# Expert rows with the inner index on partitions, routing one pair further ahead

## The chip, the cores and the metric

One core of one Trainium2 chip. The metric is the device time of one execution in microseconds, the median of the runs made. Engines: TensorE (PE; its weight loads are PEld), VectorE (DVE), ScalarE (ACT), GpSimd (POOL), and SyncE (SP), which here only issues DMAs.

## The reference, cut to what matters

The input is 8 sequences of 512 tokens with 128 features, fp32. Four layers follow each other, each with a residual and a layer norm: a gated delta-rule attention with causal filters, a small mixture of experts over whole sequences, a sliding-window attention with a memory MLP that takes one gradient step, and a mixture of experts over single tokens. The change lies in the last one:

```python
logits = jnp.einsum('bsd,ed->bse', tgt, Wr) + br          # E = 8 experts
top_v, top_i = jax.lax.top_k(logits, 2)                   # two of them per token
top_w = jax.nn.softmax(top_v, axis=-1)
h = jax.nn.relu(jnp.einsum('bsd,efd->bsef', tgt, W1) + b1)   # 128 -> 512
o = jnp.einsum('bsef,edf->bsed', h, W2) + b2                 # 512 -> 128
tgt2 = jnp.einsum('bsed,bse->bsd', o, router_w)
return _layer_norm(tgt + tgt2, gamma, beta)
```

and in the last step of the layer ahead of it: after one gradient step on a two-layer MLP (all tokens together), each token passes through the updated MLP, two sigmoid gates merge its result with the attention's, and a layer norm follows.

## The kernel before, in words

**Stages.** The batch is worked in four pairs of sequences, 1,024 tokens each (`NT` = 8 blocks of 128 tokens). Steps 0 to 4 run the first three layers up to the gradients, and keep what the last stage needs in DRAM. From about 1116 us the last stage runs: weights updated by the gradient step; the expert weights `w1n`, `w2n` (8 experts each, 128 x 512) turned by TensorE, four 128 x 128 turns each, and copied from PSUM by VectorE (even ones) and ScalarE (odd ones) into `w1e` and `w2e` (lines 2549 to 2561, 1161 to 1164, 1794 to 1797).

**Preparing a pair.** In this order, across the engines: `memory_z` (8 matmuls of 512 columns, bias and silu on ScalarE as `memory_hidden`), `gate` 0, `memory_answer` (8 matmuls), `memory_out`, `gate` 1 (each gate a tanh of 128 x 1024 on ScalarE), `merge`, `turn_merged`, `third_sum`, `norm_stats`, `root`, `norm_apply` (the normalised rows `x3`), `turn_x3`, `x3_transposed`, `route` (logits on TensorE, top two on VectorE with one exponential on ScalarE), `rank` and `place`. `place` gives each token a slot per expert, rounded up to tiles of 128 rows, so a pair has `MT` = 23 tiles of rows that belong to one expert each, and writes per tile the offset of its expert's weights into a table (`tab_pe`, `tab_dve`).

**Moving rows.** GpSimd scatters the rows of `x3` by 16 indirect DMAs to `xs_d` in DRAM (line 535); SyncE fetches them as tiles, in three chunks (line 2689). Results go back the same way: `give` stores three chunks to `os_d` (line 2694), GpSimd gathers them by 16 indirect DMAs (line 544) and `fourth_sum` on VectorE adds the two, weighted.

**A tile.** At the start of a pair TensorE and VectorE each read the 23 offsets of their table into registers (`value_load`, lines 2586 and 1368). Then per tile j: `x_turn` transposes the rows (TensorE, bank 0), `x_turned` copies them (ScalarE); `hidden` is one matmul with the rows stationary and 512 weight columns moving; `with_bias` adds the bias, broadcast to all partitions (VectorE, line 1313); `h_turn` turns the result, four transposes (line 2536); ScalarE's `hidden` applies the relu over 512 columns (line 1791); `answer` is four matmuls that add up, the hidden rows stationary (line 2545); `answered` adds the second bias (VectorE, line 1321). `answer` runs one tile behind `h_turn`.

**Order.** Each engine runs its own list, written out by hand, and waits on semaphores. In the tile loop of pair k all work of pair k+1's preparation and of pair k-1's end stands at fixed j: on TensorE memory_z at j = 0 to 2, the gates at 3 and 7, the answers at 4 and 5, route at 15, rank at 17; on VectorE place at 18. GpSimd's list is scatter(0), then per pair gather(k-1), scatter(k+1).

## Time and profile before

| | us |
|---|---|
| median of three runs | 1632.49 (1627.05 to 1634.01) |
| the profiled execution | 1626.97 |
| its span, first to last instruction | 1625.2 |
| PE busy in it | 1154.7 (71%) |
| DVE busy | 817.7 (50%) |
| ACT busy | 512.9 (32%) |
| POOL busy | 211.6 (13%) |

PE is busy for 81.9 of the 89.3 us of pair 0's tiles, and for none of the 16.8 us behind them. The granted clock is given as a share of 2.4 GHz: 1.00 is that, 0.50 is 1.2 GHz, between them a stretch had both. Line numbers are those of the kernel before; a line is where an instruction is issued, often in a helper called from elsewhere. Fp32 matmuls stand as two instructions each. Rows of the timeline join neighbours of the same line.

### The profile page before, as it was taken

To read this page: it belongs to the slowest core of one execution; us is meant where nothing else is said; L and a number is where in the kernel's file an instruction comes from. 1 tells how busy PE (TensorE), PEld (TensorE's weight loads), DVE (VectorE), ACT (ScalarE), POOL (GpSimd) and SP (SyncE) were. 2 spreads that over 40 slices of the span, in tenths; PEclk is the share of its full clock that TensorE was granted. 3 is DMA by queue.
4 is the path that set the end of the run, shared out by engine and by line. 5 is a ranking of instruction groups with operands and counts; after the bars stand their busy time and mean duration, and the time that the engine had idled before them with its cause. 6 is when DMAs were issued, how large, how long until landed. Compare 5 with 4: busy or idle time off the path is not lost. (4 is left out here: it accounts for less than half of the span.)

```text
span 1625.2 us, 30504 instructions
## 1 busy us (share of the span) xinstructions
PE 1154.7 (71%) x12569; PEld 708.0 (44%) x12569; DVE 817.7 (50%) x1901; ACT 512.9 (32%) x747; POOL 211.6 (13%) x273
## 2 busy tenths in 40 slices
PE   1695647879858869868779766678439678598580
PEld 1334424465424465434365344424216546366460
DVE  2473256851776841766841853244404428348264
ACT  0332235233345333345334332222113233243130
POOL 4000010000220000310000310011030340611603
PEclk8686668978988978878989976798769889799795
DMA  4210002000002000002000040001121121301311
GB/s 100 65 34 4 2 13 55 28 3 15 1 13 55 27 4 15 0 13 56 27 4 15 1 148 27 14 0 65 39 63 49 48 70 62 106 22 30 111 43 37
DMA packets 61008, 60.38 MB, mean 37 GB/s; under 512 B 12112, under 2 KB 47752, under 8 KB 60808
## 3 DMA queue, kind: packets, MB, share of 16 engines
q1 hardware_dynamic: 56776, 50.04, 10.6%
q0 software_dynamic: 4096, 8.40, 1.7%
q8 instruction: 102, 1.67, 0.4%
q14 instruction: 34, 0.28, 0.1%
HBM read 30.92 MB, written 21.63 MB: 32 GB/s over the span
## 5 line engine op out<-in xcount | busy, mean ns | idle before, releaser
L1313 DVE TENSOR_TENSOR middle<-PS,b_rep 128x512 f32<-128x512 f32 x92 | 63.4, 689 | 132.3 <-PE PS L2527 131.9
L481 POOL TENSOR_TENSOR dzsum<-dzsum,front 128x512 f32<-128x512 f32 x32 | 50.3, 1573 | 566.3 <-DVE front L994 566.3
L1959 PE MATMUL PS<-middle,late_host 128*32 128x512 f32 x960 | 107.8, 601 | 6.2 <-ACT middle L1486 4.2
L2527 PE MATMUL PS<-middle 128*128 x184 | 104.2, 650 | 0.0
L2545 PE MATMUL PS<-middle,hT 128*128 x736 | 99.4, 280 | 0.0
L2545 PEld LDWEIGHTS PS<-middle,hT 128*128 128x128 f32 x736 | 91.5, 195 | 0.3
L1791 ACT ACTIVATE hT<-PS 128x512 f32<-128x512 f32 x92 | 54.6, 594 | 111.7 <-PE PS L2536 111.6
L2520 PE MATMUL PS<-ident,middle 128*128 128x128 f32 x92 | 27.7, 301 | 79.4 <-DMA middle<-xs_d 77.9
L535 POOL DMA_INDIRECT xs_d<-front,idx x48 | 46.3, 964 | 226.4 <-DVEq L1292 212.7
L1908 PE MATMUL PS<-middle 32*32 32x64 f32 (+1 forms) x3072 | 48.1, 221 | 35.8 <-issue 35.8
L2536 PEld LDWEIGHTS PS<-ident,middle 128*128 128x128 f32 x368 | 46.5, 146 | 53.2 <-issue 40.0
L544 POOL DMA_INDIRECT middle<-os_d,idx x64 | 60.5, 946 | 65.1 <-DMA os_d<-middle 45.7
L2235 PE MATMUL PS<-w,front 128*128 128x512 f32 x64 | 39.6, 704 | 40.3 <-DVE front L994 40.3
L1784 ACT ACTIVATE middle<-PS 128x128 f32<-128x128 f32 x92 | 25.4, 276 | 124.2 <-PE PS L2520 124.2
L1321 DVE TENSOR_TENSOR middle<-PS,b_rep 128x128 f32<-128x128 f32 x92 | 26.2, 285 | 75.1 <-PE PS L2545 74.8
L1959 PEld LDWEIGHTS PS<-middle,late_host 128*32 128x32 f32 x960 | 31.4, 110 | 73.7 <-issue 68.3
L2536 PE MATMUL PS<-ident,middle 128*128 128x128 f32 x368 | 57.2, 279 | 8.4 <-ACT hT L1791 5.7
L1908 PEld LDWEIGHTS PS<-middle 32*32 32x32 f32 x3072 | 44.5, 117 | 40.1 <-issue 39.8
L1622 ACT ACTIVATE front<-front 128x512 f32<-128x512 f32 x32 | 20.2, 631 | 121.1 <-DVE front L966 121.0
L2183 PE MATMUL PS<-ident,front 128*128 128x128 f32 x128 | 28.7, 417 | 35.1 <-ACT front L1592 35.1
L2520 PEld LDWEIGHTS PS<-ident,middle 128*128 128x128 f32 x92 | 14.2, 154 | 83.3 <-DMA middle<-xs_d 78.6
L1480 ACT ACTIVATE middle<-PS 128x512 f32<-128x512 f32 x32 | 19.1, 598 | 94.9 <-PE PS L1959 94.9
(450 smaller groups left out, 2550.6 us busy)
## 6 DMA issues: line engine op xcount, KB each, us to landing
middle<-v_pad SPq DMA_DIRECT2D x64, 135.0 KB, 3.0
xs_d<-_attn_hidden_states_dram SPq DMA_DIRECT2D x2, 1472.0 KB, 8.9
middle<-xs_d SPq DMA_DIRECT2D x4, 576.0 KB, 6.9
os_d<-middle SPq DMA_DIRECT2D x4, 576.0 KB, 3.6
x_tc<-_attn_hidden_states_dram SPq DMA_DIRECT2D x4, 512.0 KB, 4.0
x_d<-front SPq DMA_DIRECT2D x4, 512.0 KB, 2.9
x2T_d<-xe SPq DMA_DIRECT2D x4, 512.0 KB, 3.7
swaT_d<-front SPq DMA_DIRECT2D x4, 512.0 KB, 2.9
```

What stands on the lines that cost most here:

```text
L481: pool.tensor_tensor(dzsum[:, :], dzsum[:, :], dz[:, t % 2, :], ALU.add).then_inc(s("dzsum"), 1)
L535: pool.indirect_dma_start(xs_d[k % 2], bass.IndirectOffsetOnAxis(idx[:, k % 2, a, t:t + 1], 0), x3[k % len(x3)][:, t * D:(t + 1) * D], Non ...
L544: pool.indirect_dma_start(got[:, a, t * D:(t + 1) * D], None, os_d[k % 2], bass.IndirectOffsetOnAxis(idx[:, k % 2, a, t:t + 1], 0)).then_i ...
L1313: dve.tensor_tensor(h_tok[:, g % 2, :], banks(1 + g % 2), b_rep[:, :, :].rearrange("p e c -> p (e c)")[:, bass.ds(at, FH)], ALU.add)\
L1791: act.activation(hT[g % 2][:, :], banks(3), ACT.Relu).then_inc(s2("hT"), 1)
L1908: mm = pe.matmul(at[r], lhs[r], rhs[r], **kw)
L1959: mm = pe.matmul(banks(bank)[DH * c:DH * c + DH], tap_w[:, c, FIRQ[k] + q, :], vs[:, c, b, at:at + L], start=(q == 0), stop=(4 * q + 3 == k))
L2235: pe.matmul(banks(7), eT[:, b, c * P:(c + 1) * P], w2[:, :], start=True, stop=True).then_inc(s("da"), 1)
L2520: pe.transpose(banks(0)[:, 0:P], xs[:, j, :], ident[:, :]).then_inc(s2("x_turn"), 1)
L2527: pe.matmul(banks(1 + g % 2), xt[:, g % 2, :], w1e.rearrange("p e f -> p (e f)")[:, bass.ds(at, FH)], start=True, stop=True).then_inc(s2(" ...
L2536: mm = pe.transpose(banks(3)[:, m * P:(m + 1) * P], h_tok[:, g % 2, m * P:(m + 1) * P], ident[:, :])
L2545: mm = pe.matmul(banks(6 + g % 2)[:, 0:D], hT[g % 2][:, m * P:(m + 1) * P], w2e.rearrange("p e f -> p (e f)")[:, bass.ds(at + m * P, D)], ...
```

## The change

Four things. The hidden layer is computed with the inner index on partitions: the weights are stationary, taken 128 columns at a time from a buffer with a fixed address (`w1s`, two halves), into which VectorE copies the tile's 512 weight columns; the turned rows move. The bias `b1t` is a column per partition then, and goes into ScalarE's relu, four of them of 128 columns; the broadcast b1 and `h_turn` are gone. Second, preparation runs one pair further ahead: pair 1 up to its normalised rows before the first tile, pair k+2 in the loop of pair k; `route`, `rank` and `place` of pair k+1 come at j = 0 to 3 of pair k. Third, the turns of the expert weights are spread between the steps of pair 0's preparation. Fourth, `answer(j)` moves into turn j of the loop; SyncE fetches the next pair's chunks within a pair; stores are counted by chunk; ScalarE reads a table of its own.

Shortened, the core of the diff:

```diff
-            def with_bias(k, j, at):
+            def weights(k, j, at):
                 g = MT * k + j
-                dve.wait_ge(s2("h"), g + 1)
                 if g >= 2:
-                    dve.wait_ge(s2("h_turned"), g - 1)
-                dve.tensor_tensor(h_tok[:, g % 2, :], banks(1 + g % 2), b_rep[...][:, bass.ds(at, FH)], ALU.add)\
-                    .then_inc(s2("h_tok"), 1)
+                    dve.wait_ge(s2("h"), g - 1)
+                dve.tensor_copy(w1s[:, g % 2, :], w1e.rearrange("p e f -> p (e f)")[:, bass.ds(at, FH)]).then_inc(s2("w1s"), 1)
...
+            experts(0)
+            experts(2)
             merge(0, 0)
+            experts(4)
+            experts(6)
             merge(0, 1)
+            experts(8)
             third_sum(0)
             norm_stats("x3", 0, 0, x3[0], every)
+            experts(10)
             norm_apply("x3", 0, 0, x3[0], x3[0], every)
+            experts(12)
+            experts(14)
             route(0)
             place(0)
+            merge(1, 0)
+            merge(1, 1)
+            third_sum(1)
+            norm_stats("x3", 0, 1, x3[1], every)
+            norm_apply("x3", 0, 1, x3[1], x3[1], every)
...
+                nxt, far, prev = k + 1, k + 2, k - 1
+                dve.wait_ge(s2("tables"), 3 * (k + 1))
+                at = [dve.value_load(tab_dve[0:1, k % 2, j:j + 1], min_val=0, max_val=(E - 1) * FH) for j in range(MT)]
+                weights(k, 0, at[0])
+                weights(k, 1, at[1])
+                for j in range(MT):
+                    if nxt < PAIRS:
+                        if j == 1:
+                            route(nxt)
+                        if j == 3:
+                            place(nxt)
+                    if far < PAIRS:
+                        if j == 7:
+                            merge(far, 0)
+                        if j == 11:
+                            merge(far, 1)
+                        if j == 18:
+                            third_sum(far)
...
+                    answered(k, j, at[j])
+                    if j + 2 < MT:
+                        weights(k, j + 2, at[j + 2])
...
@@ ScalarE @@
+            def hidden(k, j, at):
                 g = MT * k + j
-                act.wait_ge(s2("h_turned"), g + 1)
+                act.wait_ge(s2("h"), g + 1)
                 if g >= 2:
                     act.wait_ge(s2("o"), g - 1)
-                act.activation(hT[g % 2][:, :], banks(3), ACT.Relu).then_inc(s2("hT"), 1)
+                for m in range(4):
+                    act.activation(hT[g % 2][:, m * P:(m + 1) * P], banks(1 + g % 2)[:, m * P:(m + 1) * P], ACT.Relu,
+                                   bias=b1t[:, :, :].rearrange("p e m -> p (e m)")[:, bass.ds(at + m, 1)]).then_inc(s2("hT"), 1)
...
+                act.wait_ge(s2("tables"), 3 * (k + 1))
+                at = [act.value_load(tab_act[0:1, k % 2, j:j + 1], min_val=0, max_val=(E - 1) * 4) for j in range(MT)]
...
+                        if j == 1:
+                            route_exp(nxt)
+                        if j in (3, 4, 5):
+                            for n in ((0, 1, 2), (3, 4, 5), (6, 7))[j - 3]:
+                                memory_hidden(far, n)
+                        if j == 6:
+                            gate(far, 0)
+                        if j == 9:
+                            memory_out(far)
+                        if j == 10:
+                            gate(far, 1)
+                        if j == 19:
+                            root("x3", 0, far)
+                        if j == 22:
+                            x3_transposed(far)
+                        if j == 12:
+                            root("yn", 1, prev)
                         if j == 18:
                             root("x4", 1, prev)
+                    hidden(k, j, at[j])
...
@@ TensorE @@
+            def hidden(k, j):
                 g = MT * k + j
                 pe.wait_ge(s2("xt"), g + 1)
                 if g >= 2:
-                    pe.wait_ge(s2("h_tok"), g - 1)
-                pe.matmul(banks(1 + g % 2), xt[:, g % 2, :], w1e[...][:, bass.ds(at, FH)], start=True, stop=True).then_inc(s2("h"), 1)
+                    pe.wait_ge(s2("hT"), 4 * (g - 1))
+                pe.wait_ge(s2("w1s"), g + 1)
+                for m in range(4):
+                    mm = pe.matmul(banks(1 + g % 2)[:, m * P:(m + 1) * P], w1s[:, g % 2, m * P:(m + 1) * P], xt[:, g % 3, :], start=True, stop=True)
+                mm.then_inc(s2("h"), 1)
...
+                for j in range(MT):
                     if j + 2 < MT:
                         x_turn(k, j + 2)
                     if j + 1 < MT:
+                        hidden(k, j + 1)
+                    if nxt < PAIRS:
+                        if j == 0:
+                            route(nxt)
+                        if j == 2:
+                            rank(nxt)
...
+                        if j in (7, 8):
+                            for n in range(4 * (j - 7), 4 * (j - 6)):
+                                memory_answer(far, n)
+                        if j == 13:
+                            turn_merged(far)
+                        if j == 22:
+                            turn_x3(far)
+                    answer(k, j, at[j])
...
@@ SyncE @@
             for k in range(PAIRS):
                 if k + 2 < PAIRS:
                     take(k + 2)
+                give(k, 0)
                 give(k, 1)
+                if k + 1 < PAIRS:
+                    fetch(k + 1, 0)
+                    fetch(k + 1, 1)
                 if k:
                     store(k - 1)
                 give(k, 2)
+                if k + 1 < PAIRS:
+                    fetch(k + 1, 2)
```

## Rows read from the trace of the kernel before

**Rows 1.** The page of the kernel before, its first line.

```profile
span 1625.2 us, 30504 instructions
```

**Rows 2.** Timeline: first hidden and last answered of pairs (start, us, line, idle before).

```profile
1203.71 0.51 PEld L2527 LDWEIGHTS PS<-middle 128*128 128x128 f32 x2
...
1292.01 0.29 DVE L1321 TENSOR_TENSOR middle<-PS,b_rep 128x128 f32<-128x128 f32 x1 [0.73 <-PE PS L2545]
...
1504.64 0.29 DVE L1321 TENSOR_TENSOR middle<-PS,b_rep 128x128 f32<-128x128 f32 x1 [0.81 <-PE PS L2545]
...
1521.76 0.50 PEld L2527 LDWEIGHTS PS<-middle 128*128 128x128 f32 x2
...
1577.29 0.29 DVE L1321 TENSOR_TENSOR middle<-PS,b_rep 128x128 f32<-128x128 f32 x1 [0.74 <-PE PS L2545]
```

**Rows 3.** Timeline: two tiles of pair 3, and its last ones.

```profile
1559.85 0.97 PEld L2545 LDWEIGHTS PS<-middle,hT 128*128 128x128 f32 x8
...
1560.74 0.14 PEld L2520 LDWEIGHTS PS<-ident,middle 128*128 128x128 f32 x1
...
1561.16 0.28 ACT L1784 ACTIVATE middle<-PS 128x128 f32<-128x128 f32 x1 [0.41 <-PE PS L2520]
...
1562.15 0.97 PEld L2545 LDWEIGHTS PS<-middle,hT 128*128 128x128 f32 x8
...
1574.95 2.01 PEld L2545 LDWEIGHTS PS<-middle,hT 128*128 128x128 f32 x16
...
1576.26 0.29 DVE L1321 TENSOR_TENSOR middle<-PS,b_rep 128x128 f32<-128x128 f32 x1 [1.11 <-PE PS L2545]
```

**Rows 4.** Lines 630 and 1164 (copies; ns min/median/max), and two neighbours on VectorE.

```profile
L630 DVE COPY dzsum<-middle x1: 418/418/418, 56.4 to 56.4; 64x512 f32<-64x512 f32 x1
...
L1164 DVE COPY middle<-PS x8: 680/692/692, 1120.7 to 1133.0; 128x512 f32<-128x512 f32 x8
...
1356.72 0.26 DVE L1321 TENSOR_TENSOR middle<-PS,b_rep 128x128 f32<-128x128 f32 x1
...
1356.89 0.68 DVE L1313 TENSOR_TENSOR middle<-PS,b_rep 128x512 f32<-128x512 f32 x1
```

**Rows 5.** Lines 1757 (with a bias column, from 1200 us) and 1791 (without).

```profile
L1757 ACT ACTIVATE front<-PS,b1c x24: 687/687/687, 1209.2 to 1431.5; 128x512 f32<-128x512 f32 x24
...
L1791 ACT ACTIVATE hT<-PS x92: 576/597/598, 1211.7 to 1575.3; 128x512 f32<-128x512 f32 x92
```

**Rows 6.** Timeline: routing and placing pair 0 on VectorE, first and last instructions.

```profile
1168.58 0.23 DVE L1219 TENSOR_TENSOR late_host<-PS,late_host 128x64 f32<-128x64 f32 x1 [6.75 <-PE PS L2500]
...
1174.36 0.23 DVE L1253 TENSOR_TENSOR late_host<-late_host 128x64 f32<-128x64 f32 x1
...
1179.10 0.21 DVE L1306 TENSOR_REDUCE late_host<-late_host 128x8 f32<-128x64 f32 x1
```

**Rows 7.** Timeline: a memory_z of pair 1 and its silu.

```profile
1214.15 0.30 PEld L2453 LDWEIGHTS PS<-middle,w1T 128*128 128x128 f32 x2 [0.75 <-ACT front L1757]
...
1215.31 0.69 ACT L1757 ACTIVATE front<-PS,b1c 128x512 f32<-128x512 f32 x1 [0.36 <-PE PS L2453]
```

**Rows 8.** Lines 2586 and 1368, register loads, of pair 3, then of pair 0.

```profile
L2586 PEldq TENSOR_LOAD <-tab_pe x23: 293/301/873, 1503.8 to 1519.3; - x23
...
L1368 DVEq TENSOR_LOAD <-tab_dve x23: 298/304/900, 1504.7 to 1519.7; - x23
...
L1368 DVEq TENSOR_LOAD <-tab_dve x23: 297/301/558, 1179.2 to 1193.3; - x23
```

**Rows 9.** Timeline: pair 0's answers, and its rows normalised.

```profile
1136.56 7.13 PE L2461 MATMUL PS<-front,w2T 128*128 128x512 f32 x16 [0.56 <-DVE w2T L1166]
...
1159.69 2.14 DVE L1200 TENSOR_SCALAR front<-front,late_host 128x128 f32<-128x128 f32 x8
```

**Rows 10.** Busy time and granted clock of two stretches (the windows' columns as printed).

```profile
core 0: us, PE busy (x) PEld busy (x) DVE busy (x) ACT busy (x) POOL busy (x), PEclk, DMA share, GB/s
...
1089.00:1094.00 5.00, 5.00 (x8) 1.73 (x6) 0.73 (x2) 0.00 (x1) 0.98 (x1) 0.66 0.00 0
...
1099.00:1104.00 5.00, 3.03 (x7) 0.96 (x7) 2.67 (x4) 1.15 (x2) 0.55 (x1) 0.94 0.00 0
```

More of the change, by code:

```diff
@@ L296, in program @@
         slot = part("late", "slot", 2, NT)
-        w_ab = part("late", "w_ab", 2, 2 * NT).rearrange("p k (a t) -> p k a t", a=2)
+        w_ab = part("late", "w_ab", PAIRS, 2 * NT).rearrange("p k (a t) -> p k a t", a=2)
         stat6 = part("late", "stat6", 2, NT * 6).rearrange("p n (t s) -> p n t s", s=6)
@@ L1160, in _, with experts @@
                     .then_inc(s2("updated"), 1)
-            for n in range(0, 2 * E, 2):
+            def experts(n):
                 dve.wait_ge(s2("e_turned"), n + 1)
@@ L1797, in _ @@
                 act.activation(dst, banks(turn_bank(n)), ACT.Copy).then_inc(s2("e_odd"), 1)
-                if n > E:
-                    memory_hidden(0, n - E - 1)
-                    memory_hidden(0, n - E)
+            act.wait_ge(s2("updated"), 4)
+            for n in range(8):
+                memory_hidden(0, n)
+            experts(1)
+            experts(3)
             memory_out(0)
             gate(0, 0)
+            experts(5)
+            experts(7)
             gate(0, 1)
+            experts(9)
@@ L1804, in _ @@
             root("x3", 0, 0)
+            experts(11)
+            experts(13)
+            experts(15)
             x3_transposed(0)
             route_exp(0)
+            for n in range(8):
+                memory_hidden(1, n)
+            gate(1, 0)
+            memory_out(1)
+            gate(1, 1)
+            root("x3", 0, 1)
+            x3_transposed(1)
+            act.wait_ge(once("e_loaded"), 16 * (len(small_late_loads) + len(expert_loads)))
             for k in range(PAIRS):
-                nxt, prev = k + 1 if k + 1 < PAIRS else None, k - 1 if k else None
+                nxt, far, prev = k + 1, k + 2, k - 1
+                act.wait_ge(s2("tables"), 3 * (k + 1))
+                at = [act.value_load(tab_act[0:1, k % 2, j:j + 1], min_val=0, max_val=(E - 1) * 4) for j in range(MT)]
+                act.sem_inc(s2("act_has"), 1)
@@ L2517, in x_turn @@
                         pe.wait_ge(s2(f"xs{c}"), 16 * (k + 1))
-                if g:
-                    pe.wait_ge(s2("xt"), g)
-                pe.transpose(banks(0)[:, 0:P], xs[:, j, :], ident[:, :]).then_inc(s2("x_turn"), 1)
-            def hidden(k, j, at):
+                if g >= 2:
+                    pe.wait_ge(s2("xt"), g - 1)
+                pe.transpose(banks((0, 3)[g % 2])[:, 0:P], xs[:, j, :], ident[:, :]).then_inc(s2("x_turn"), 1)
+            def hidden(k, j):
                 g = MT * k + j
@@ L2547, in answer, with experts @@
                 mm.then_inc(s2("o"), 1)
-            for n in range(2 * E):
-                if n == 5:
-                    pe.wait_ge(s2("stepped"), 4)
-                if n >= 6:
-                    pe.wait_ge(s2(("e_even", "e_odd")[n % 2]), (n - 6) // 2 + 1)
-                for m in range(4):
-                    src = w1n[:, n, m, :] if n < E else w2n[:, n - E, m * P:(m + 1) * P]
-                    mm = pe.transpose(banks(turn_bank(n))[:, m * P:(m + 1) * P], src, ident[:, :])
-                mm.then_inc(s2("e_turned"), 1)
-                if n == E:
-                    pe.wait_ge(s2("updated"), 2)
-                if n >= E:
-                    memory_z(0, n - E)
+            def experts(first_n, last_n):
+                for n in range(first_n, last_n):
+                    if n < 2:
+                        pe.wait_ge(s2("ready2"), n + 1)
+                    if n == 5:
+                        pe.wait_ge(s2("stepped"), 4)
+                    if n >= 6:
+                        pe.wait_ge(s2(("e_even", "e_odd")[n % 2]), (n - 6) // 2 + 1)
+                    for m in range(4):
+                        src = w1n[:, n, m, :] if n < E else w2n[:, n - E, m * P:(m + 1) * P]
+                        mm = pe.transpose(banks(turn_bank(n))[:, m * P:(m + 1) * P], src, ident[:, :])
+                    mm.then_inc(s2("e_turned"), 1)
             pe.wait_ge(s2("updated"), 1)
-            pe.wait_ge(s2("e_even"), 7)
             for m in range(4):
@@ L2570, in _ @@
             mm.then_inc(s2("w2_turned"), 1)
+            pe.wait_ge(s2("updated"), 2)
+            for n in range(8):
+                memory_z(0, n)
+            experts(0, 4)
             pe.wait_ge(s2("ready2"), 1)
@@ L2580, in _ @@
             rank(0)
+            for n in range(8):
+                memory_z(1, n)
+            gate(1, 0)
+            for n in range(8):
+                memory_answer(1, n)
+            gate(1, 1)
+            turn_merged(1)
+            turn_x3(1)
             pe.wait_ge(s2("e_even"), E)
@@ L2589, in _ @@
                 x_turn(k, 1)
-                hidden(k, 0, at[0])
-                for j in range(MT + 1):
+                hidden(k, 0)
+                for j in range(MT):
                     if j + 2 < MT:
@@ L2701, in _ @@
             take(1)
+            sp_.wait_ge(s2("e_even"), E)
+            sp_.wait_ge(s2("e_odd"), E)
+            for c in range(len(CHUNKS)):
+                fetch(0, c)
             for k in range(PAIRS):
-                fetch(k)
-                give(k, 0)
                 if k + 2 < PAIRS:
                     take(k + 2)
+                give(k, 0)
                 give(k, 1)
+                if k + 1 < PAIRS:
+                    fetch(k + 1, 0)
+                    fetch(k + 1, 1)
                 if k:
```

198 lines of the change are left out of this document (72 added, 126 removed).

## The prediction

> **What bounds the kernel now.** I read in this order: the page (the span, the 40 slices, the chain that ended last), the timeline of the stage that the change touches, then single lines of it, and last the clock by stretches. The profiled execution took 1626.97 us around a span of 1625.2 [rows 1]; the three timed runs have a median of 1632.49 (1627.05 to 1634.01). My sum is made against the profiled execution, and I take the after kernel's median to lie within 0.3% of what the sum gives.
>
> The change touches nothing before 1116 us. From there the stage is: turn the expert weights and prepare pair 0 (to 1178), scatter and fetch (to 1203), four pairs of 23 row tiles, and a tail of 48 us behind the last tile. Measured from the first `hidden` of a pair to the start of its last `answered`, the pairs take 88.3 us (1203.71 to 1292.01), again 88.3 (pairs 1 and 2 repeat the pattern) and 55.5 for pair 3 (1521.76 to 1577.29), which prepares no successor [rows 2]. Between them lie three pauses without a tile, 17.9, 18.1 and, the one shown, 17.1 us (1504.64 to 1521.76) [rows 2]; the reader sees a DMA wait there, but that is the wait that came last, not the only one.
>
> In pair 3 a tile costs 2.30 us, from one `answer` to the next (1559.85 to 1562.15), and TensorE has no gap [rows 3]: a transpose, `hidden` 0.86, four turns, `answer` 0.89. VectorE and ScalarE have slack. So TensorE bounds a tile, because each of its groups waits for something finished a tile ago.
>
> **The tile loop after.** The four turns (about 0.44) leave. `hidden` becomes four matmuls with 128 moving columns, each with its own weight load, the form of `answer`: 0.89. TensorE's work is 0.11 + 0.89 + 0.89 = 1.89 a tile. But look at who is behind whom. On VectorE `weights(j+2)` stands behind `answered(j)`, which waits for `answer(j)`; on TensorE the next group is `hidden(j+2)`, which needs that copy. With zero at the first weight load of an `answer`: `answered` starts at 1.31 (from 1574.95 to 1576.26) [rows 3]; the next VectorE instruction 0.17 to 0.20 later, take 0.20 [rows 4]; the copy, 512 fp32 columns from SBUF to SBUF, 0.42 (a copy of that form took 418 ns, its PSUM kin 690: ends 0.42 and 0.69) [rows 4]; 0.06 to release TensorE, so `hidden` at 1.99, `answer` at 2.88. A tile goes from 2.30 to 2.88, up to 3.15 at the other end of the copy.
>
> ScalarE inside that loop: the transposed rows are read 0.42 after the transpose's load [rows 3], at 1.31, the relus follow from 1.49. A 512-column activation with a bias column takes 687 ns, without 597 [rows 5]; so one of 128 columns (0.28 without bias, the copy of the transposed rows) takes, as an estimate, some 0.37, and 0.25 behind a like one. Four end at 2.61, TensorE needs them at 2.82: hidden by 0.2. A dynamic bias address that costs more than 0.05 each would show; fully serial relus (4 x 0.37) would make the tile 3.0, that is the other end. The Trainium skill, "ScalarE: Activation LUTs", section "What ACT_TABLE_LOAD costs", gives 280 ns + 0.833 ns a column with a pointer bias and an overlap of 93 ns; by it the four would end at 2.76, still hidden.
>
> A pair starts with TensorE at 1.2 GHz, as now: `hidden(2)` comes at 6.5, `hidden(22)` at 6.5 + 20 x 2.88 = 64.1, its relus end at 66.4, the last `answered` starts at 67.8. That is a bare pair.
>
> **What stands between.** Before, `relu(j)` had a whole tile of slack; now `answer(j)` needs it in the same turn, so each ScalarE instruction put ahead of it that waits for fresh work stalls TensorE. VectorE has 2.4 us a tile for other work.
> - Roots (statistics 1.5 on VectorE from 1.85, root, relus 1.12): `answer` at 4.8 for 2.88, 1.9 each. Pair 3 has two: 71.6.
> - Routing the next pair (pairs 0 to 2): the logits stand before `answer(0)`, 16 short matmuls, 3.0 (2.0 to 3.6 by the clock); VectorE's chain of 6.0 (1168.58 to 1174.59) [rows 6] sits ahead of `answered(1)`, 3.7 more than its slack. Rank 0.6, placing 4.0 (ends 1179.31) [rows 6] against 2.4, 1.7, and 2.0 estimated for a lowered clock behind that stall: 11.0. Pair 2: 67.8 + 11.0 + 3.8 = 82.6.
> - Preparing the pair after next (pairs 0 and 1): three `memory_z`: the last one's load comes 2.2 us behind the first's (0.89), at 3.12 after `hidden`, its silu 1.16 later (1214.15 to 1215.31) [rows 7], 0.59 on the relus: `answer` at 6.05 for 0.89, 5.2, twice; the two others 4.1; two gates 4.4 each; eight answers 6.9; memory_out 0.9, turning 0.9, the x3 turns and their copy 2.6, a root 1.9. Sum 36.5; placing then hides under the first 5.2 (9.3 for routing). Pair 0: 67.8 + 36.5 + 9.3 = 113.6. Pair 1 has the previous pair's work as well (a root 1.9, sums of 4.4 us at j = 11 2.0, 3.6 us ahead of the root at j = 18 4.0, 0.3): 121.8.
>
> Together 389.6, for 88.3 x 3 + 55.5 = 320.4 before: +69.2. Such stalls lower the clock now and then (below): 4 us in each of pairs 0 and 1, +8.
>
> **The pause between pairs.** Routing ahead takes the scatter and the fetch out of it. What is late next is in no busy count: TensorE and VectorE read 23 tile offsets into registers, one by one: 15.5 us on TensorE (first load at 1503.8, last at 1519.3) and 15.0 on VectorE (1504.7 to 1519.7), 15.7 with the last one's steps [rows 8]. They start when the last tile leaves the queue, and nothing in the change moves them; ScalarE gets 23 of its own. After: last `answered` at 0, loads to 15.7, copy to 16.2, `hidden` at 16.3. Three times 16.3 for 53.1: -4.2.
>
> **The head.** Before, VectorE's loads ran under the scatter (1179.2 to 1193.3) [rows 8]. Order now: the turns are spread as filler; pair 0's answers start at 1132.5 instead of 1136.56 [rows 9] (the first turns wait for the updated weights, 2.3 us; the eight z run alone), the gates overlap turns, so the scatter starts some 3.7 us earlier and its rows are there by 1199. But then all three engines prepare pair 1 first: z from 1175.6 at the lower clock, gate and tanh to 1190.0; answers to the normalised rows took 25.3 (1136.56 to 1161.83) [rows 9], less one gate of 3.1, so 1212.2. Only now VectorE starts its 15 us of loads, TensorE's follow at 1213, and ScalarE's at 1214.3, behind the copy of x3T, end at 1229.4; `hidden(0)` at 1229.75 for 1203.71 [rows 2]: +26.0. Bounds: 15 less if the loads overlapped, 5 more if the clock stays low throughout.
>
> **At nothing:** the bias columns' load (4-byte pieces, with the weights' loads at 953, 160 us before use); the smaller broadcast bias; stores and buffers counted by chunk; fixed idx and weight columns per pair; SP's new order (the fetch of k+1 in front of store and last give: those wait for work later in the same pair, and 20 us of scatter from j = 4 on fits; gather(k-1) starts 4 us into the pause and ends 26 in, `fourth_sum` comes 41 in). Without that cover a late fetch costs what it costs now, 17 us. The tail is the same chain.
>
> **Sum:** 1626.97 + 69.2 + 8 - 4.2 + 26.0 = 1726.0; 1727 as a median.
>
> **Rivals.**
> Loads run ahead: if the sequencers read the offsets while the last tiles and pair 1's preparation run, three pauses shrink to 2 and the head by 15: 1727 - 43 - 15 = 1669. For it: they use no engine time; against: they began only at the pair's end each time [rows 8].
> The clock oscillates: a tile at 1.2 GHz costs 2.28 + 0.20 + 0.42 + 0.06 + 1.75 = 4.71, 1.83 more; a third of 88 tiles so, +54: 1781. For it: in a stretch of the stage before, with about 2 us of pause in every 5.7, the granted clock was 0.66 in one 5 us slice (1.2 GHz in part) and 0.94 in another [rows 10]; against: here the pause is 1.0 in 2.88, and TensorE stayed at full clock through the short ones of pairs 0 to 2.
> The Trainium skill, "TensorE: Matmul & The Clock Gate", section "A second HAM failure mode: psum-queue depth-cycling", tells of matmuls cycling through PSUM banks whose small idles made the clock swing; that is this rival.
> Faster: the loop becomes TensorE's. If the copy ran before `answered`, or the relus and loads never held TensorE, a tile costs 1.89, the bare pair 46, the head 1215, the pauses 2: 1579. It decides wherever VectorE is free 1 us before `hidden`. For it: VectorE was half idle; against: the written order.
> No net effect: stalls half of mine and the loads hidden: about 1632.
>
> **Chances.** Forecast 0.67; loads ahead 0.13; clock 0.13; faster 0.04; none 0.03. The range 1668 to 1788 takes in the first three in their middle and the copy's other end (+24). A measurement here tells 0.5% from no change: faster 0.05, same 0.03, slower 0.92.
>
> **What would show it.** In bare tiles one `answer` each 2.9 us, VectorE waiting for TensorE and TensorE for the copy's line; relus ending before TensorE asks; no DMA wait between pairs, yet 16 us of pause with loads on three queues; the first tile near 1230; the tail unchanged. A tile under 2.5 us, or pauses under 10, would make the forecast wrong.

## The result, and the profile after

The changed kernel takes 1758.09 us (median of 4 runs, 1744.85 to 1763.24) for 1631.51 (4 runs, 1627.05 to 1634.01) beside it: ratio 1.077, 95% interval 1.074 to 1.081. The forecast was 1727, in a range of 1668 to 1788. The profiled execution has a span of 1760.1 us for 1625.2 [rows 1].

The page of the changed kernel: its first line, and from the costliest groups (busy us, mean ns of one | idle us just before, and what ended it).

```profile
span 1760.1 us, 31530 instructions
...
L2567 PE MATMUL PS<-xt,middle 128*128 128x128 f32 x736 | 129.6, 331 | 72.9 <-DVE middle L1316 64.7
...
L1324 DVE TENSOR_TENSOR middle<-PS,b_rep 128x128 f32<-128x128 f32 x92 | 26.8, 291 | 274.2 <-PE PS L2577 274.1
L2577 PE MATMUL PS<-middle,hT 128*128 x736 | 119.0, 314 | 42.8 <-ACT hT L1809 42.8
...
L1809 ACT ACTIVATE hT<-PS,b1t 128x128 f32<-128x128 f32 x368 | 104.4, 371 | 8.1 <-PE PS L2567 8.1
...
L1316 DVE COPY middle<-middle 128x512 f32 x92 | 38.6, 424 | 58.9 <-issue 58.9
```

L2567 is `hidden`, L2577 `answer`, L1324 `answered`, L1316 the copy of the weights, L1809 the four relus with their bias, L1801 the read of the transposed rows. A turn is one pass of the loop over tiles, and a bare tile is a turn in which no engine has work of another pair. TensorE waits for the copy 64.7 us, and VectorE waits for `answer` 274.1 us: each waits for the other. No engine is short of time: TensorE is busy for 68% of the span, VectorE for 45%.

One bare tile of pair 3 after (timeline: start, us, line), which answers to [rows 3]:

```profile
1645.09 0.29 DVE L1324 TENSOR_TENSOR middle<-PS,b_rep 128x128 f32<-128x128 f32 x1 [2.29 <-PE PS L2577]
1645.11 0.28 ACT L1801 ACTIVATE xt<-PS 128x128 f32<-128x128 f32 x1 [1.61 <-PE PS L2558]
1645.28 1.14 ACT L1809 ACTIVATE hT<-PS,b1t 128x128 f32<-128x128 f32 x4
1645.30 0.42 DVE L1316 COPY middle<-middle 128x512 f32 x1
1645.83 0.97 PEld L2567 LDWEIGHTS PS<-xt,middle 128*128 128x128 f32 x8 [1.00 <-ACT xt L1801]
...
1646.72 0.97 PEld L2577 LDWEIGHTS PS<-middle,hT 128*128 128x128 f32 x8
...
1648.01 0.29 DVE L1324 TENSOR_TENSOR middle<-PS,b_rep 128x128 f32<-128x128 f32 x1 [2.29 <-PE PS L2577]
```

2.92 us from one `answered` to the next, for 2.30 from one `answer` to the next in [rows 3]. The copy starts 0.21 behind `answered`, `hidden` 0.53 after that, `answer` 0.89 later, and 1.29 on the next `answered`: 0.21 + 0.53 + 0.89 + 1.29. The releaser that the page puts on the weight load is the read of the rows; that ended at 1645.39, long before, and the matmul row of the page names the right one, the copy, which ended at 1645.72.

A pause between pairs after, to set beside [rows 2] and [rows 8]: the last `answered` of pair 0, the first copy and `hidden` of pair 1, and the offset reads of VectorE and TensorE in the same stretch (ns min/median/max, first and last start).

```profile
1357.94 0.29 DVE L1324 TENSOR_TENSOR middle<-PS,b_rep 128x128 f32<-128x128 f32 x1 [4.77 <-PE PS L2577]
...
1373.66 0.76 DVE L1316 COPY middle<-middle 128x512 f32 x2 [15.43 <-issue]
...
1374.21 1.78 PEld L2567 LDWEIGHTS PS<-xt,middle 128*128 128x128 f32 x8 [0.86 <-ACT xt L1801]
...
L1384 DVEq TENSOR_LOAD <-tab_dve x23: 296/304/923, 1358.0 to 1372.9; - x23
...
L2632 PEldq TENSOR_LOAD <-tab_pe x23: 293/301/993, 1357.1 to 1372.3; - x23
```

16.27 us, and the wait has become "issue", time with nothing to wait for in the profile: the DMA wait of before is gone, the reads alone fill it.

Where the 134.9 us between the two spans lie, by the landmarks that the forecast used (first `hidden` and last `answered` of each pair); for the four pairs the last column is the length that was forecast, without and with the 4 us for the clock, elsewhere the difference:

| stretch | before | after | difference | forecast |
|---|---|---|---|---|
| start to the stage (untouched) | 1116.4 | 1128.3 | +11.9 | 0 |
| head, to the first `hidden` | 87.3 | 108.4 | +21.1 | +26.0 |
| pair 0 | 88.3 | 121.2 | +32.9 | 113.6 + 4 |
| pair 1 | 88.3 | 141.5 | +53.2 | 121.8 + 4 |
| pair 2 | 88.3 | 86.1 | -2.2 | 82.6 |
| pair 3 | 55.5 | 76.4 | +20.9 | 71.6 |
| three pauses | 53.1 | 48.7 | -4.4 | -4.2 |
| tail | 47.9 | 49.5 | +1.6 | 0 |

Two rows of it are off by much: pair 1, and the start, which the change does not touch. Busy time and granted clock of the four pairs after:

```profile
core 0: us, PE busy (x) PEld busy (x) DVE busy (x) ACT busy (x) POOL busy (x), PEclk, DMA share, GB/s
1237.00:1358.00 121.00, 84.92 (x467) 66.70 (x466) 31.71 (x110) 43.61 (x130) 15.54 (x16) 0.88 0.08 25
1374.00:1516.00 142.00, 102.51 (x467) 78.23 (x467) 49.11 (x181) 44.26 (x133) 22.13 (x23) 0.73 0.10 28
1532.00:1618.00 86.00, 62.31 (x411) 56.19 (x410) 39.74 (x151) 33.15 (x118) 22.82 (x23) 0.84 0.16 47
1634.00:1711.00 77.00, 55.13 (x390) 49.66 (x389) 30.49 (x113) 30.80 (x117) 7.05 (x8) 0.91 0.09 27
```

Pairs 0 and 1 have the same 467 matmuls, but pair 1's take 102.5 us of TensorE for 84.9, at a granted clock of 0.73 for 0.88. VectorE has 49.1 us of work for 31.7, the previous pair's sums.

### The profile page after: what moved, and what is told of

Read it like the earlier page. It is cut to its first block and busy times, and to the rows that moved or that the text cites. A ratio compares the mean times of both kernels' runs of the same rounds, so it can differ in the third digit from the quotient of the medians.

```text
span 1760.1 us, 31530 instructions
## 1 busy us (share of the span) xinstructions
PE 1198.2 (68%) x12753; PEld 766.6 (44%) x12753; DVE 791.3 (45%) x1905; ACT 557.2 (32%) x1022; POOL 214.0 (12%) x273
## 5 line engine op out<-in xcount | busy, mean ns | idle before, releaser
L2567 PE MATMUL PS<-xt,middle 128*128 128x128 f32 x736 | 129.6, 331 | 72.9 <-DVE middle L1316 64.7
L2567 PEld LDWEIGHTS PS<-xt,middle 128*128 128x128 f32 x736 | 112.6, 234 | 94.3 <-ACT xt L1801 82.2
L1324 DVE TENSOR_TENSOR middle<-PS,b_rep 128x128 f32<-128x128 f32 x92 | 26.8, 291 | 274.2 <-PE PS L2577 274.1
L2577 PE MATMUL PS<-middle,hT 128*128 x736 | 119.0, 314 | 42.8 <-ACT hT L1809 42.8
L2577 PEld LDWEIGHTS PS<-middle,hT 128*128 128x128 f32 x736 | 107.3, 223 | 57.6 <-issue 57.6
L1809 ACT ACTIVATE hT<-PS,b1t 128x128 f32<-128x128 f32 x368 | 104.4, 371 | 8.1 <-PE PS L2567 8.1
L1801 ACT ACTIVATE xt<-PS 128x128 f32<-128x128 f32 x92 | 25.2, 277 | 255.8 <-PE PS L2558 255.8
L2558 PE MATMUL PS<-ident,middle 128*128 128x128 f32 x92 | 28.4, 318 | 59.0 <-issue 59.0
L1316 DVE COPY middle<-middle 128x512 f32 x92 | 38.6, 424 | 58.9 <-issue 58.9
L653 DVE SCALAR_TENSOR_TENSOR middle<-middle,conv_w 128x1024 f32<-128x1024 f32 x36 | 46.3, 1286 | 1.3
L2491 PE MATMUL PS<-middle,w1T 128*128 128x512 f32 x64 | 39.2, 760 | 9.0 <-DVE late_host L1310 9.0
```

What stands on the lines that cost most here:

```text
L653: ins = dve.scalar_tensor_tensor(out=dst, in0=sh, scalar=w, in1=dst, op0=ALU.mult, op1=ALU.add)
L1316: dve.tensor_copy(w1s[:, g % 2, :], w1e.rearrange("p e f -> p (e f)")[:, bass.ds(at, FH)]).then_inc(s2("w1s"), 1)
L1809: act.activation(hT[g % 2][:, m * P:(m + 1) * P], banks(1 + g % 2)[:, m * P:(m + 1) * P], ACT.Relu, bias=b1t[:, :, :].rearrange("p e m -> ...
L2491: pe.matmul(banks(4 + n % 2), w1T[:, m, :], bx2T[:, b * L:(b + 1) * L], start=True, stop=True).then_inc(s2("zT"), 1)
L2567: mm = pe.matmul(banks(1 + g % 2)[:, m * P:(m + 1) * P], w1s[:, g % 2, m * P:(m + 1) * P], xt[:, g % 3, :], start=True, stop=True)
L2577: mm = pe.matmul(banks(6 + g % 2)[:, 0:D], hT[g % 2][:, m * P:(m + 1) * P], w2e.rearrange("p e f -> p (e f)")[:, bass.ds(at + m * P, D)], ...
```

## The experiments

Each is given with its edit to the changed kernel, where no other is named. "Pairs" is the sum of the four stretches from first `hidden` to last `answered` in its profile; in the changed kernel 425.2, with pauses of 48.7. The kernel before took 1631.5 us beside the changed kernel and 1626.3 to 1628.1 in the later sessions, and the changed kernel 1758.09 and 1749.77; the differences of medians below are against 1758.09, and each is 8.3 smaller against the second figure.

**The same kernel once more.** No edit.

> The changed kernel once more, nothing edited: a second profile. Theory (the low clock in pair 1 belongs to the kernel's stalls, the 11.9 us that its first profile was late before the stage do not): pair 1 again 135 to 145 us at a clock of 0.70 to 0.78, the time 1745 to 1763, while the start of the stage lies anywhere in 1115 to 1128, as in the other profiles. Rival (the low clock fell on pair 1 by chance in that one execution): pair 1 at 120 to 128, another pair long instead or none, and the time near 1740. Rival (the lateness belongs to the changed kernel): the stage starts at 1126 to 1130 again.

1749.77 us (1743.00 to 1752.29), ratio 1.073 [1.068, 1.077]. The four pairs took 121.3, 141.5, 86.0 and 79.7, and pair 1 again ran at 0.73: the low clock of that pair is a property of the kernel, not of one execution. The start was not. TensorE's first instruction of the stage, in the kernel before, the changed one, and the changed one again:

```profile
1116.37 1.55 PE L2441 MATMUL PS<-ones,dzsum 128*128 128x1 f32 x8 [1.88 <-SPq L2661]
```

```profile
1128.28 1.50 PE L2479 MATMUL PS<-ones,dzsum 128*128 128x1 f32 x8 [1.88 <-SPq L2705]
```

```profile
1114.62 1.50 PE L2479 MATMUL PS<-ones,dzsum 128*128 128x1 f32 x8 [1.88 <-SPq L2705]
```

In all profiles of this study it lies between 1114.3 and 1128.3. So about 12 us of the first profile's 134.9 came from stages that the change does not touch, and differ from execution to execution; the second profile's difference is 124.6, with the pairs at 428.5.

**The copy ahead of `answered` on VectorE.**

```diff
                 for j in range(MT):
+                    if j + 2 < MT:
+                        weights(k, j + 2, at[j + 2])
                     ...
                     answered(k, j, at[j])
-                    if j + 2 < MT:
-                        weights(k, j + 2, at[j + 2])
```

> The changed kernel with one move on VectorE: the copy `weights(j+2)` stands at the top of turn j, ahead of the extras and of `answered(j)`, so it waits only for `hidden(j)`. Theory (the order of the queue sets the tile: copy behind `answered`): the wait of `hidden` for the copy's line goes; next in the ring is ScalarE, whose read of the transposed rows and four relus stand in its queue between two `answer`s; a bare tile falls from 2.92 to some 2.7, the whole by 10 to 20 us of 1758, since the waits of `answer` for the relus at the extras stay. Rival (the copy itself, or TensorE with its 1.89 us of matmuls at a lower clock, sets the tile): the bare tile stays at 2.9 and the time within 5 us.

1702.74 us (ratio 1.047 [1.044, 1.050]), 55 less. The bare tile went to 2.75, as the theory had it: then `answer`, the next read of rows and the four relus are the ring, the closed chain of waits that sets the time of a turn; that is argued from the order of the queues and goes with the next two runs. The whole moved far more than the 10 to 20 us of the theory. The pairs took 108.7, 122.1, 75.7 and 70.6, 48.1 less in all (the other 12.8 of the span are the start's scatter). 0.17 on some 45 bare tiles is 8. The rest lies in the turns with other work, where the copy no longer comes behind a late `answered` as well, and in pair 1, whose clock rose from 0.73 to 0.84.

**The relus at the top of ScalarE's turn.**

```diff
                 for j in range(MT):
+                    hidden(k, j, at[j])
                     if j + 2 < MT:
                         x_turned(k, j + 2)
                     ...
-                    hidden(k, j, at[j])
```

> The changed kernel with one move on ScalarE: the four relus of tile j stand at the top of turn j, ahead of the read of transposed rows j+2 and of all extras (silu, tanh, roots, copies). Theory (extras ahead of the relus stall `answer` in the turns that have them, and the copy sets the bare tile): the bare tile stays at 2.9, the stalls at the silus, gates, roots and at the x3 turns go, about 40 to 50 us over pairs 0 to 3, so 1708 to 1720; the pauses of 16 us and the head stay. Rival (those turns are long because the clock fell, not because of the order): time falls by under 15 us.

1682.85 us (1.032 [1.028, 1.036]), 75 less: pairs 98.0, 105.2, 78.4 and 69.1, 74.5 less, at clocks of 0.94, 0.87, 0.89 and 0.97. The bare tile stayed at 2.92 in a row of turns, and pair 3's two turns with roots went from 5.78 and 4.86 to 2.92. What a silu did to a tile is to be read in pair 1, turn 3, first in the changed kernel (timeline of ScalarE's silu L1774 and relus, TensorE's `answer`):

```profile
1401.96 0.69 ACT L1774 ACTIVATE front<-PS,b1c 128x512 f32<-128x512 f32 x1 [0.95 <-PE PS L2491]
1402.82 0.69 ACT L1774 ACTIVATE front<-PS,b1c 128x512 f32<-128x512 f32 x1 [0.17 <-PE PS L2491]
1403.40 1.13 ACT L1809 ACTIVATE hT<-PS,b1t 128x128 f32<-128x128 f32 x4
1404.67 0.53 PEld L2577 LDWEIGHTS PS<-middle,hT 128*128 128x128 f32 x4 [2.72 <-issue]
```

and with the relus first:

```profile
1376.62 0.69 ACT L1774 ACTIVATE front<-PS,b1c 128x512 f32<-128x512 f32 x1 [1.02 <-PE PS L2491]
1376.88 0.19 PEld L2577 LDWEIGHTS PS<-middle,hT 128*128 128x128 f32 x1 [0.24 <-issue]
...
1377.51 0.69 ACT L1774 ACTIVATE front<-PS,b1c 128x512 f32<-128x512 f32 x1 [0.21 <-PE PS L2491]
```

In the first the relus stand behind the third silu and `answer` waits 2.72 us; in the second its relus are long done, and it runs while the third silu is still to come. These are the 5.2, 4.1 and 4.4 of the forecast's list: they were real, and its sizes add up to less than what they cost, since the clock fell with them.

**Both.**

> Both moves in the changed kernel: copy `weights(j+2)` at the top of VectorE's turn, relus at the top of ScalarE's. Theory (the two orders are all that holds the tile above TensorE's own work of 1.89): a bare tile falls to 1.9 to 2.1, pairs to about 55 to 80 us each, some 110 to 130 us in all, to 1630 to 1650, near the kernel before; the pauses and the head stay. Rival (ScalarE's five instructions of a tile, or the clock, bind next): a bare tile stays above 2.4, and the time above 1680.

1600.63 us, ratio 0.984 [0.981, 0.987]: 1.6% below the kernel before, clear of 1 but under 2%. Pairs 79.9, 86.0, 58.0 and 50.2, 151.1 less, more than the 48.1 and 74.5 apart, because each order alone leaves the other's wait in the ring. A bare tile:

```profile
1507.76 0.97 PEld L2567 LDWEIGHTS PS<-xt,middle 128*128 128x128 f32 x8
...
1508.05 0.29 DVE L1324 TENSOR_TENSOR middle<-PS,b_rep 128x128 f32<-128x128 f32 x1 [1.27 <-PE PS L2577]
1508.17 0.29 ACT L1801 ACTIVATE xt<-PS 128x128 f32<-128x128 f32 x1
1508.25 0.41 DVE L1316 COPY middle<-middle 128x512 f32 x1
1508.65 0.97 PEld L2577 LDWEIGHTS PS<-middle,hT 128*128 128x128 f32 x8
...
1509.94 0.29 DVE L1324 TENSOR_TENSOR middle<-PS,b_rep 128x128 f32<-128x128 f32 x1 [1.27 <-PE PS L2577]
```

1.89 us, TensorE without a gap (no idle time stands behind its rows). The copy still costs 0.41 and the relus 1.14; beside TensorE's work they cost nothing. So the change's new form of the tile is the better one (1.89 for 2.30), and the order of two queues made it 2.92.

**The offsets read one in each turn.** On each of the three engines (`value_load` of turn j+1 behind `hidden` on TensorE and behind the relus on ScalarE, of turn j+3 behind the copy on VectorE):

```diff
-                at = [pe.value_load(tab_pe[0:1, k % 2, j:j + 1], ...) for j in range(MT)]
+                offset = lambda j: pe.value_load(tab_pe[0:1, k % 2, j:j + 1], ...)
+                at = [offset(0)]
                 ...
                     if j + 1 < MT:
                         hidden(k, j + 1)
+                        at.append(offset(j + 1))
```

> The changed kernel with the 23 tile offsets of a pair read one in each turn on TensorE, VectorE and ScalarE (three ahead on VectorE) instead of all ahead of the pair. Theory (the loads are the pause, 0.65 to 0.7 us each in series, and most of what the head grew by): three pauses of 16 shrink to 2 to 4, the head by 12 to 14; if a load in each turn hides under the tile's idle, the time falls by 50 to 55 us, to about 1705; if it costs 0.3 us of each turn on the ring, by 25. Rival (the pause is the fetch of the rows or the clock's return, with the loads beside it): pauses stay above 10 us and the time falls by under 15.

1703.26 us (1.047 [1.044, 1.050]), 55 less. The pauses are 3.19, 3.17 and 3.17, the head is 12.8 shorter (104.9 to 92.1 from the turning of `w2`), and the pairs stay (425.9). The reads were 13.1 of the 16.3 us of each pause and 12.8 of the 21.1 us that the head grew by.

**The same edit in the kernel before.**

> The kernel before with the 23 tile offsets of a pair read one in each turn (two ahead) on TensorE and VectorE, nothing else. Theory (in the kernel before the fetch of the scattered rows and the offset reads run side by side in the pause, each about 16 to 17 us): the pauses keep 15 to 18 us and the time stays within 8 us of 1627.5. Rival (the reads alone are the pause): pauses below 10 us, the time 20 to 45 us lower. Rival (the reads now slow the tile, whose `hidden` and bias need a fresh offset each turn): 0.2 to 0.6 us on 92 tiles, 20 to 55 us higher.

1628.69 us (12 runs), ratio 1.001 [0.999, 1.003]. Its pauses are 17.03, 16.89 and 17.03 for 17.9, 18.1 and 17.1. Timeline from the last `answered` of pair 0 to the first transpose of pair 1:

```profile
1291.71 0.29 DVE L1321 TENSOR_TENSOR middle<-PS,b_rep 128x128 f32<-128x128 f32 x1 [0.74 <-PE PS L2548]
1292.03 0.37 SPq L2701 DMA_DIRECT2D os_d<-middle  x1
1304.56 1.57 SPq L2696 DMA_DIRECT2D middle<-xs_d  x3
1307.70 0.18 PEld L2523 LDWEIGHTS PS<-ident,middle 128*128 128x128 f32 x1 [16.33 <-DMA middle<-xs_d]
```

The fetch is issued at 1304.56, when the scatter has ended, and TensorE waits for it 16.33 us, reads or no reads. So in the kernel before the pause had two reasons of one length, side by side. The change removed one, spreading the reads removes the other, and either alone gives next to nothing.

**Both orders and the spread reads.**

> Both moves of the queue order (copy first on VectorE, relus first on ScalarE) and the offsets read one per turn, together. Theory (the three causes are separate and add up: queue order 158 us, loads 55 us): the kernel with both moves took 1600.6, less three pauses of 13 and 13 of the head, so about 1548 (1542 to 1556), a bare tile 1.9, pauses 2 to 4. Rival (with TensorE now bound at 1.89 a tile, an offset read of 0.65 us in each turn no longer hides, since TensorE's queue cannot run ahead of the read): tiles 2.3 to 2.5, so the gain of the loads is eaten: 1580 to 1605.

1561.12 us (1560.71 to 1563.86), ratio 0.960 [0.957, 0.962]. 13 more than the sum of parts: the pauses are 3.2, 4.6 and 3.5 and the head 12.8 shorter, as expected, but its start came 6.4 later than that of the kernel it is compared with, and the pairs took 281.2 for 274.1. Bare tiles are 1.89 to 1.90, so the rival (reads in each turn slow the tile) is out. Of the 7.1, 3.3 is one turn of pair 3. Waits of VectorE in that pair:

```profile
DVE front L1335 <- DMA middle<-os_d,idx: 3.5, 1, 3.5
```

**The previous pair's sums two turns later** (to the kernel above; `fourth_sum` at turns 10 to 13 and what hangs on it).

> The kernel with both queue moves and spread offsets, and on VectorE and ScalarE the previous pair's final sums, norms and scaling two turns later (sums at turns 10 to 13 instead of 8 to 11, the root at 14 and 19, the last norm at 21 and 22). Theory (a fast pair reaches the sums before the gathered rows are there, VectorE waits 3.5 us for that DMA in pair 3, and the copy of the next weights stands behind it): the 5.24 us turn of pair 3 falls to 1.9 to 2.5, the time by 3 to 6 us from 1561. Rival (the stall is made up for by the slack of later turns, and the tail starts later because the last norm is later): within 2 us.

1558.15 us (5 runs), ratio 0.956 [0.953, 0.959]; the 5.24 turn fell to 1.90. The output of this version is wrong: the last part of the scaling adds the rows of another pair. Its time stands for the order of the work alone, and the next version has the scaling ahead of turn 18, where the right rows are still there.

> As the later sums, but the last part of the scaling (it adds x3 of the previous pair) stands at turn 17, ahead of the turn 18 at which x3 of the pair after next goes into the same buffer; in the kernel above it stood behind it and so added the wrong pair's rows, at the same cost in time. Theory (the wait of VectorE for the gathered rows in pair 3 was worth 3 to 6 us): 1552 to 1558 for 1561 with the sums at their old turns, the 5.24 us turn gone. Rival (two scaling steps of 1.1 us each in turn 17 hold the next copy and give it back): 1559 to 1563.

1557.88 us (6 runs, 1550.81 to 1561.36), ratio 0.957 [0.954, 0.960]; VectorE's wait for the gathered rows in pair 3 is 1.1 for 3.5, and the turn took 1.89. The interval overlaps that of the sums at their old turns, so 3 us are likely and not shown. It is the fastest version here with the right output, 4.3% below the kernel before.

**Routing one pair further ahead undone**, in the kernel with both orders and spread reads: pair 1 is prepared inside pair 0, routed and placed at its turns 16 and 18, and fetches and stores have the order of before.

> The kernel with both queue moves and spread offsets, but the routing one pair further ahead undone: pair k+1 is prepared, routed and placed inside pair k, in the turns and with the order of fetches and stores of the kernel before; pair 1 is no longer prepared ahead of the first tile. Theory (routing ahead is worth the fetch in three pauses, less its head): against the kernel with all three, head 8 to 12 shorter, three pauses 17 for about 4, and pair 2 some 20 longer for the preparation that it takes over: 40 to 55 us more, so 1590 to 1603. Rival (preparing in the tile loop hides so well that the order of preparation is worth little): within 15 us of the kernel with all three.

1590.51 us, ratio 0.977 [0.974, 0.980], 29 more. Head 14.4 shorter (77.8 for 92.2), pauses 18.04, 17.60 and 17.78 for 11.3 in all, so +42.1, pairs 287.5 for 281.2, +6.3; the start came 4.2 earlier. The same stretch as above:

```profile
1275.45 0.29 DVE L1324 TENSOR_TENSOR middle<-PS,b_rep 128x128 f32<-128x128 f32 x1 [1.39 <-PE PS L2570]
...
1278.14 0.76 DVE L1316 COPY middle<-middle 128x512 f32 x2 [2.40 <-issue]
...
1292.65 0.29 PEld L2551 LDWEIGHTS PS<-ident,middle 128*128 128x128 f32 x2 [17.52 <-DMA middle<-xs_d]
```

VectorE has its weights ready at 1278.9; the rows come 13.7 us later. Preparing pair 1 ahead costs 14 in the head; what that and routing ahead buy is the 42 in the pauses.

**Four idle-time transposes.** Ahead of `hidden`, into the bank that it then overwrites; their result goes nowhere.

```diff
                     pe.wait_ge(s2("hT"), 4 * (g - 1))
+                for m in range(4):
+                    pe.transpose(banks(1 + g % 2)[:, m * P:(m + 1) * P], ident[:, :], ident[:, :])
                 pe.wait_ge(s2("w1s"), g + 1)
```

> The changed kernel with four extra transposes of a constant on TensorE ahead of each `hidden`, into the bank that `hidden` then overwrites; their result is used by nothing. They keep TensorE busy for 0.44 us of the 1.0 us that it waits in a bare tile. Theory that the low clock after the stalls is what the forecast missed in pair 1 (141.5 for 121.8): the clock holds better, pair 1 falls by 10 to 20 us, the time by 15 to 25. Rival (the low clock follows stalls of many us at the silus, gates and routing, which so little filler doesn't fill; or the longer turns are the queue's order): time within 8 us of the changed kernel, bare tiles still 2.92.

1722.87 us (1719.23 to 1726.32), ratio 1.058 [1.055, 1.061]: 35 less by doing more, and 27 less against the second measurement of the changed kernel. Its pairs:

```profile
core 0: us, PE busy (x) PEld busy (x) DVE busy (x) ACT busy (x) POOL busy (x), PEclk, DMA share, GB/s
1230.00:1347.00 117.00, 90.79 (x557) 72.14 (x555) 31.86 (x110) 43.70 (x130) 15.47 (x16) 0.92 0.09 26
1363.00:1488.00 125.00, 93.30 (x559) 73.49 (x558) 48.65 (x180) 44.30 (x132) 22.40 (x23) 0.90 0.11 32
1505.00:1585.00 80.00, 64.72 (x502) 58.89 (x500) 39.71 (x150) 33.25 (x118) 21.90 (x23) 0.97 0.17 50
1602.00:1675.00 73.00, 63.00 (x481) 57.34 (x479) 30.18 (x112) 30.54 (x115) 6.42 (x7) 0.95 0.10 28
```

116.9, 124.9, 79.8 and 72.8: 30.8 less in all, 16.6 of them in pair 1, whose clock rose from 0.73 to 0.90 with 92 matmuls more. The low clock was the cause of most of what pair 1 had over its forecast. In the spans the pauses and the head took 3.0 of it back, and another 7.6 of their difference is the start's scatter. One thing is left open: the bare tile fell too, from 2.92 to 2.85 (some 3 us in all), and the profile names no releaser for it.

## Why the prediction was right, and where it was not

**The tile: right.** Forecast 2.88, measured 2.92, with each interval as forecast within 0.05: copy 0.42, `hidden` 0.11 behind its end, `answer` 0.89 later. The relus end 0.30 before `answer` starts (forecast 0.2). That the order of VectorE's queue, not the copy's cost, was the reason is shown by the run with the copy first (2.75) and the one with both (1.89, the forecast's figure for TensorE alone).

**Four relus.** One takes 371 ns (forecast 0.37), four in a row 1.14 us (1.12). The Trainium skill, "ScalarE: Activation LUTs", section "What ACT_TABLE_LOAD costs", has 280 ns + 0.833 ns a column and an overlap of 93 ns, which as an estimate makes 387 ns for one and 1.27 us for the four. The trace is 0.13 below it, which changed nothing here.

**The pauses: right.** 16.27, 15.90 and 16.48 for 16.3 each, and for the forecast reason; the spread reads took 13 of each away. Routing ahead, priced at -4.2 here, is worth 42 us of pause once the reads are spread.

**The head: right in kind, 5 too large.** +21.1 in both profiles of the kernel for +26.0. VectorE's reads begin 90.3 us into the stage (1218.6), where the forecast's working put them at 95.8 (1212.2 on the clock of before): the preparation was priced too high. The trace splits the 5.5: pair 1's first `memory_z` starts 2.4 earlier than forecast (56.8 us into the stage for 59.2), so that part is pair 0's preparation; from there to the first answer it is 14.0 for 14.4, and from the answers to VectorE's reads, behind the normalised rows, 19.5 for 22.2. The spread reads gave 12.8 of it back, undoing the preparation of pair 1 another 14.4.

**The stalls of the turns with other work: right in place, one overlap wrong.** They sit where the forecast put them: turn 3 of pair 0 takes 11.8 and turn 4 9.6, the gates' turns 7.1, roots and x3's turns 4.7 to 5.8 for 2.92. With the clock held up by the extra transposes the four pairs take 116.9, 124.9, 79.8 and 72.8 for the forecast's 113.6, 121.8, 82.6 and 71.6: 394.4 for 389.6. For the silus, gates, roots and x3's turns the cause, ScalarE's order, is shown by the relus first (-74.5).

Turn 3 is another matter. The forecast made it 8.1 (2.88 + 5.2) and wrote "placing then hides under the first 5.2". It does not. In turn 3 of pair 0 in the changed kernel TensorE's timeline has

```profile
1256.31 1.13 PE L2567 MATMUL PS<-xt,middle 128*128 128x128 f32 x8 [0.79 <-DVE middle L1316]
1260.29 3.00 PE L2491 MATMUL PS<-middle,w1T 128*128 128x512 f32 x6 [2.85 <-DVE late_host L1310]
1265.18 2.07 PE L2577 MATMUL PS<-middle,hT 128*128 x8 [1.90 <-ACT hT L1809]
```

L2491 is `memory_z`, L1310 the last instruction of `place`: the kernel's `memory_z` of a new pair waits for the semaphore of the placing, so TensorE stands idle for 2.85 us before the silus' stall begins, and the two add up. With the extra transposes it is 2.6 and 2.9 us in pairs 0 and 1, of the 3.3 and 3.1 that those pairs then had over the forecast. No change of the relus' or the copy's place touches this wait: with both orders turn 3 of pair 0 still takes 11.3 us, and 10.5 in the fastest kernel, beside bare tiles of 1.9. It is the longest turn left. The one run that has `memory_z` and the placing apart, routing ahead undone, changes much else, so what moving them alone would give is not shown.

**The clock: the step that missed.** "Such stalls lower the clock now and then: 4 us in each of pairs 0 and 1, +8." It was mis-sized: against the run with the extra transposes the clock's part is up to 30.8 us, over all four pairs, and 16.6 of it in pair 1; "up to", as the transposes also took 0.07 off each bare tile. The forecast argued from the kernel before, where TensorE kept the full clock through its short pauses, and priced each stall by itself. But pair 1 has the most of them in a row (placing, three turns of silus, two gates, and the sums). Busy time and granted clock from 40 to 60 us behind the first `hidden` of pair 1, in the changed kernel

```profile
1414.00:1434.00 20.00, 14.02 (x42) 8.59 (x42) 1.25 (x4) 5.50 (x16) 2.15 (x3) 0.66 0.10 30
```

and with the extra transposes

```profile
1403.00:1423.00 20.00, 15.35 (x77) 10.36 (x78) 2.42 (x6) 6.07 (x18) 0.81 (x1) 0.97 0.09 27
```

TensorE is busy for 14 to 15 us in both; 42 matmuls at 0.66, mostly its lower level (1.2 GHz), fill what 77 fill at 0.97, the short transposes among them. The two windows hold turns 4 to 6 and 5 to 7; the same turns 4 to 6 took 29.5 us and 22.8. Why pair 0 came up to full clock in the changed kernel (1.00 from 1277 to 1340) while pair 1, with the same stalls and more on VectorE, stood between 0.50 and 0.67 in every 10 us from 1380 to 1440, stays open.

The Trainium skill, "TensorE: Matmul & The Clock Gate", section "A second HAM failure mode: psum-queue depth-cycling", has the clock swing where matmuls cycle through PSUM banks with small idles between groups; the trace agrees only where the idles were of several us: bare tiles with 1.0 idle in 2.92 ran their matmuls at full speed (eight weight loads in 0.97). The rival built on it, a third of all bare tiles at 1.2 GHz, was not what happened. Low clock came in the stalled turns instead, and cost up to 30.8 of its 54.

**The start and the tail.** Nothing was forecast; the start's 11.9 was scatter, as the second profile shows (1.8 earlier than before), the tail's 1.6 came twice (49.5 and 49.6). Of it 1.4 lies between GpSimd's first and second gather of the last pair, 2.80 us apart for 1.39 in the kernel before; what holds the second one back stays open.

**The sum.** 1727 for 1758.09, and 1749.77 in the second session. 99.0 us were forecast and the spans differ by 134.9 and 124.6. In the first: 11.9 start, 27.6 pairs, -4.9 head, -0.2 pauses and 1.6 tail make up the 35.9 but for rounding. Of the 27.6, up to 22.8 is the clock beyond the 8 that were forecast for it, and 4.8 is what the pairs had over the forecast with the clock held up, beside which the trace shows the wait for the placing. Of the rivals, "loads run ahead" fell (the pauses), "faster" named the right mechanism (a copy ahead of `answered` and relus that never hold TensorE give 1.89, with reads spread 1561 measured for its 1579), but not this kernel's order.

## What to carry to other kernels

Where two engines hand work back and forth, draw the ring through the queues as written: an instruction for the tile after next that stands behind one which waits for this tile turns slack into latency; here two lines moved in two queues made 1758 into 1601, and a loss of 7.7% into a gain of 1.6%. Before paying for the removal of one wait, look for a second one of the same length beside it: the fetch and the reads of offsets each hid the other. And price a clock that falls by the whole stretch of stalls, not by one stall. Where the forecast lets one stall hide under another, look in the kernel for a semaphore between the two.

## What the runs showed of the hardware

- Reading an integer from SBUF into a register for an address costs the queue 0.68 us on VectorE and 0.69 on TensorE in the pause shown (22 steps from the first of 23 reads to the last, in 14.9 and 15.2 us), though its `TENSOR_LOAD` shows 0.30; 23 in a row at a pair's start are 16 us, one in each turn left the bare tile at 1.89 to 1.90.
- Work that is thrown away can pay: 92 times four transposes made the kernel 27 to 35 us faster, with the granted clock of pair 1 at 0.90 for 0.73.
- The stages ahead, which no edit touches, ended anywhere from 1114.3 to 1128.3 us in the profiles of the changed kernel and its variants. A difference of one profile is to be split by stage before any of it is explained.
